# A gated state-space block with a mixture feed-forward: the opening reordered, one transposition and one product put into the next phase

**Trace summary.** How to read it: one execution, slowest core, us unless ns; L and a number is a source line. 1 busy time by engine, 2 the same in 40 slices (tenths; PEclk the granted TensorE clock), 3 DMA queues, 4 the chain that set the end, 5 groups by cost and what they waited for, 6 DMA issues and landing times.

```text
span 592.0 us, 9391 instructions
## 1 busy us (share of the span) xinstructions
PE 516.1 (87%) x3162; PEld 392.7 (66%) x3162; DVE 458.4 (77%) x839; ACT 395.5 (67%) x702; POOL 483.2 (82%) x362
## 2 busy tenths in 40 slices
PE   6658689898985999999969999999699998999686
PEld 2147579767875697769668787677566765676453
DVE  3648799978976999779887999786677878788630
ACT  2366476958773878487946787578579777987321
POOL 0088779979998999979997999699889998888700
PEclk9768899999977999999988999999999999999969
DMA  4198000006520001045220000075000000000000
GB/s 88 40 335 304 2 0 2 37 6 219 172 72 0 2 1 54 0 148 197 90 72 2 19 2 18 6 262 184 19 19 0 19 18 19 19 3 18 19 1 35
DMA packets 17986, 37.29 MB, mean 63 GB/s; under 512 B 5505, under 2 KB 6017, under 8 KB 17938
## 3 DMA queue, kind: packets, MB, share of 16 engines
q1 hardware_dynamic: 17938, 36.69, 17.9%
HBM read 32.23 MB, written 4.46 MB: 62 GB/s over the span
## 4 chain that ended last, share of the span: by engine, by line
PE 52%; POOL 22%; ACT 10%; issue 8%; DVE 5%; DMA 1%; DVEq 0%; POOLq 0%; ACTq 0%; SPq 0%
PE p_s L676 15%; POOL state L504 12%; PE p_y L695 11%; POOL dbu L491 6%; PE p_v L727 5%; PE p_f L718 4%; PE p_tr L644 4%; DVE state L1110 3%; PE p_pr L608 3%; ACT da L895 2%; POOL pair_b L467 2%; PE p_pr L601 1%; PE p_s L601 1%; PE p_pr L619 1%; ACT L847 1%
## 5 line engine op out<-in xcount | busy, mean ns | idle before, releaser
L504 POOL TENSOR_TENSOR state<-state,c_bc 128x1024 f32<-128x1024 f32 (+1 forms) x160 | 307.4, 1929 | 39.4 <-DVE state L1110 36.5
L1110 DVE TENSOR_TENSOR_SCAN state<-da,p_s 128x512 f32<-128x512 f32 (+1 forms) x160 | 175.7, 1105 | 58.3 <-PE p_s L676 54.6
L676 PEld LDWEIGHTS p_s<-pair_b,du_t 128*128 128x128 f32 x1280 | 171.4, 202 | 38.2 <-issue 23.0
L676 PE MATMUL p_s<-pair_b,du_t 128*128 128x128 f32 x1280 | 185.5, 288 | 6.8 <-ACT du_t L853 5.3
L695 PE MATMUL p_y<-ident,state 128*128 128x128 f32 x1024 | 151.7, 277 | 0.5 <-POOL state L504 0.5
L895 ACT ACTIVATE da<-delta,a_neg 128x512 f32<-128x512 f32 (+1 forms) x192 | 120.2, 642 | 25.1 <-DVE state L1110 24.8
L695 PEld LDWEIGHTS p_y<-ident,state 128*128 128x128 f32 x1024 | 121.7, 143 | 20.8 <-issue 18.3
L491 POOL TENSOR_TENSOR dbu<-du,pair_b 128x1024 f32<-128x1024 f32 (+1 forms) x64 | 116.5, 1820 | 0.1
L1110 DVE TENSOR_TENSOR_SCAN state<-p_s,dbu 128x512 f32<-128x512 f32 (+1 forms) x96 | 98.6, 1032 | 1.9 <-POOL dbu L491 1.9
L895 ACT ACTIVATE p_s<-delta,a_neg 128x512 f32<-128x512 f32 (+1 forms) x128 | 73.4, 579 | 38.4 <-DVE state L1110 37.8
L718 PE MATMUL p_f<-u_sb,h_t 128*128 128x512 f32 x112 | 55.2, 595 | 1.5 <-DVE gw L1197 1.5
(11 more groups left out here) (170 smaller groups left out, 624.8 us busy)
## 6 DMA issues: line engine op xcount, KB each, us to landing
c_bc<-bc_rows SPq DMA_DIRECT2D x32, 512.0 KB, 5.9
pair_b<-bc_rows SPq DMA_DIRECT2D x12, 512.0 KB, 5.5
xs<-in_x SPq DMA_DIRECT2D x16, 256.0 KB, 7.4
out<-ot SPq DMA_DIRECT2D x14, 256.0 KB, 2.0
cx<-in_ctx_t SPq DMA_DIRECT2D x4, 512.0 KB, 3.6
u_sb<-in_u_w SPq DMA_DIRECT2D x1, 1024.0 KB, 13.6
v_sb<-in_v_w SPq DMA_DIRECT2D x1, 1024.0 KB, 15.6
out<-state SPq DMA_DIRECT2D x2, 256.0 KB, 2.0
```

The source lines that it names most:

```text
L504: eng.tensor_tensor(pair, pair, c_bc[:, 2 * p:2 * p + 2, c0:c0 + w], ALU.mult).then_inc(po_cs, 1)
L676: mm = eng.matmul(p_s[g % BANKS][:, t * P:(t + 1) * P], du_t[:, f % 2, t, :], diagonals_of(n // 2)[:, n % 2, c0 // P + t, :], start=(t == ...
L1110: eng.tensor_tensor_scan(slot(g)[:, 0:w], decayed, added, first, ALU.mult, ALU.add).then_inc(ve_scan, 1)
```

**Old kernel.**

- time, median of 3 runs: 594.83 us (594.62 to 600.63)
- profiled execution, time: 593.71 us
- profiled execution, span: 592.0 us
- TensorE (PE) busy: 516.1 us, 87%
- GpSimd (POOL) busy: 483.2 us, 82%
- VectorE (DVE) busy: 458.4 us, 77%
- ScalarE (ACT) busy: 395.5 us, 67%
- chain that ended last: PE 52%, POOL 22%, ACT 10%, issue 8%, DVE 5%

**Task.**

```python
x_dbl = einsum('ke,bel->bkl', x_proj_w, u)            # u = silu(conv(in_proj @ ctx) + conv_b)
delta = softplus(einsum('er,brl->bel', dt_proj_w, dt_lo) + dt_proj_b)
state = state * exp(delta * A) + (delta * u) * B      # for each row, 16 states a channel
y = einsum('ben,bn->be', state, C)
x = x + tanh(g_xattn[0]) * swapaxes((y + D * u) * silu(z), 1, 2)     # z = layernorm(x)
...
sc = einsum('bth,sh->bts', h, Wr)                     # h = layernorm(x)
g = softmax(sc) * (mask of the two largest), divided by its sum
hU = einsum('bth,shr->btsr', h, U)
out = einsum('bts,btsr,srh->bth', g, hU, V)
x = x + tanh(g_ffn[0]) * out * (0.9 + 0.2 * gate)     # gate = g @ sigmoid(attr @ Wa)
```

**Modification.** It has three parts.

- The opening. The loads of x for the first two sequences and of U are put ahead of the store and the broadcasts of B and C. TensorE's in-projection of block 4, with ScalarE's and VectorE's part of its convolution, goes behind the projection of delta or into phase 0; each of the four steps of the small projection waits only for its own block of u. VectorE makes the first delta u, and the products with B for states 0 and 1 of phase 0 from a broadcast pair, where GpSimd and TensorE made them; ScalarE copies the turned delta u after the second decay. The statistics of z go from phase 0 to ahead of delta.
- The later first tile. For the tiles T = 0, 4, 8 and 12 the normalised rows and their turn move from state 15 of phase T + 4 to states 0 and 1 of phase T + 5, and GpSimd's scale for them one pair earlier.
- The product with V. The product that stood in phases 7 and 11 (`moved`) is made in states 1 to 3 of phases 8 and 12, with its output copy and store behind it. Phases 8 and 12 then hold two such products.

Some added waits are cut from the diff here.

```diff
-    PE_TILES = [(f, n) for f in range(F) for n in range(NS) if not on_pool(f, n)]
+    def on_dve(f, n):
...
+        return f == 0 and n < 2
...
+    PE_TILES = [(f, n) for f in range(F) for n in range(NS) if not on_pool(f, n) and not on_dve(f, n)]
     POOL_TILES = [(f, p) for f in range(F) for p in pool_pairs(PHASE[f][0])]
-    DIAGONALS = [(b, p) for b in range(B) for p in pe_pairs(b) if not by_act(b, p)]
+    DIAGONALS = [(0, p) for p in pe_pairs(0)[1:] + [0]]
+    DIAGONALS += [(b, p) for b in range(1, B) for p in pe_pairs(b) if not by_act(b, p)]
     by_pe = {tile: i for i, tile in enumerate(PE_TILES)}
...
+    def moved(f):
+        return 6 <= f < SPLIT and f % Q == Q - 1
...
         def broadcasts_of_b(b, p):
-            return sum(p in pool_pairs(a) for a in range(b + 1))
+            return sum(p in pool_pairs(a) for a in range(b + 1)) + (p == 0)
...
+        def wait_for_du(eng, f):
...
+            if f:
+                eng.wait_ge(po_du, f)
+            else:
+                eng.wait_ge(ve_du, 1)
...
                 eng.dma_start(gf[:, :], g_ffn.partition_broadcast(P)).then_inc(s_w, 16)
+            for k in range(Q):
+                load_x(0, k)
             eng.wait_ge(pe_in, Q)
             load_ctx(1)
-            store_bc(0)
-            broadcast_b(0, 2)
-            broadcast_c(0, 0)
-            broadcast_c(0, 1)
-            broadcast_b(0, 5)
-            for p in range(2, 5):
-                broadcast_c(0, p)
-            for k in range(Q):
-                load_x(0, k)
-            for p in range(5, PAIRS):
-                broadcast_c(0, p)
             for k in range(Q):
...
             eng.dma_start(u_sb[:, :, :], u_w.rearrange("(c p) n -> p c n", p=P)).then_inc(s_uv, 16)
+            store_bc(0)
+            broadcast_b(0, 0)
+            broadcast_c(0, 0)
+            broadcast_b(0, 2)
+            broadcast_c(0, 1)
+            broadcast_c(0, 2)
+            broadcast_b(0, 5)
+            for p in range(3, PAIRS):
+                broadcast_c(0, p)
             eng.dma_start(v_sb[:, :, :], v_w.rearrange("(c p) n -> p c n", p=P)).then_inc(s_uv, 16)
...
                     broadcast_b(b + 1, pool_pairs(b + 1)[1])
-                if f >= 6:
+                if f >= 6 and moved(f - 1):
+                    store_out(f - 7)
+                if f >= 6 and not moved(f):
                     store_out(f - 6)
...
-            diagonals(0, 0)
+            scale_of_z(0)
             diagonals(0, 1)
-            times_u(0)
+            diagonals(0, 2)
             times_b(0, pool_pairs(0)[0])
-            for i in range(2, len(pe_pairs(0))):
+            for i in range(3, len(pe_pairs(0))):
                 diagonals(0, i)
...
                 times_c(f, 0)
+                if f == 0:
+                    diagonals(0, 0)
                 if many:
...
                     diagonals(b + 1, 0)
+                if k == 0 and STATS.get(f):
+                    scale_of_f(STATS[f][0])
                 times_c(f, 5)
...
                     times_b(f + 1, pool_pairs(PHASE[f + 1][0])[0])
-                if STATS.get(f):
+                if k and STATS.get(f):
                     scale_of_f(STATS[f][0])
...
                     diagonals(b + 1, 1)
-                if f == 0:
-                    scale_of_z(0)
                 times_c(f, 6)
...
             def small_projection(b, blocks):
-                eng.wait_ge(ve_u, Q * b + Q)
                 for k in blocks:
+                    eng.wait_ge(ve_u, Q * b + Q if b else k + 1)
                     mm = eng.matmul(p_pr[0:BROW + 2 * NS, :], w_small[:, k, :], u[:, (Q * b + k) % U_RING, :],
...
             def turn_du(f):
-                eng.wait_ge(po_du, f + 1)
+                wait_for_du(eng, f)
                 turn("du", f, du[:, :], PHASE[f][3] // P)
...
                 g = NS * f + n
-                if n == 0:
...
             eng.wait_ge(s_first, 16)
-            for q in range(5):
+            for q in range(Q):
                 in_projection(q)
...
             turn_b(0)
+            in_projection(4)
             turn_du(0)
...
                 for n in range(NS):
-                    if not on_pool(f, n):
+                    if (f, n) in by_pe:
                         make_dbu(f, n)
...
                             small_projection(b + 1, range(0, 2))
+                    if n == 1 and mid >= 0 and mid % Q == 0:
+                        turn_h(mid)
                     if n == 2:
...
                         turn_gated(tail)
+                    if moved(f - 1) and 1 <= n < 4:
+                        times_v(f - 7, ([0, 1], [2], [3])[n - 1])
                     if n == 4 and f < LAST:
                         dt_projection(f + 1)
-                    if n == 5 and tail >= 0:
+                    if n == 5 and tail >= 0 and not moved(f):
                         times_v(tail, [0, 1])
...
                             turn_b(b + 1)
-                        if tail >= 0:
+                        if tail >= 0 and not moved(f):
                             times_v(tail, [2])
-                    if n == 7 and tail >= 0:
+                    if n == 7 and tail >= 0 and not moved(f):
                         times_v(tail, [3])
...
                         turn_du(f + 1)
-                    if n == 15 and Q <= f < EARLY + Q:
+                    if n == 15 and Q <= f < EARLY + Q and f % Q:
                         turn_h(f - Q)
...
                     eng.wait_ge(ve_dl, f + 1)
-                if on_pool(f, n):
+                if (f, n) not in by_pe:
                     if g >= BANKS:
...
                     if f >= 6:
-                        eng.wait_ge(ac_out, f - 5)
+                        eng.wait_ge(ac_out, f - 6 if moved(f) else f - 5)
                     eng.activation(p_v[:, 0:w], source, ACT.Tanh, bias=zr[:, b % 2, 1, k:k + 1],
...
                 if T < EARLY:
-                    eng.wait_ge(ve_sz, T + 6)
+                    eng.wait_ge(ve_sz, T + 7 if moved(T + 6) else T + 6)
+                    if moved(T + 5):
+                        eng.wait_ge(ac_out, T)
                 else:
...
             tanh_v(Q - 1)
-            conv_first(4)
+            eng.wait_ge(s_second, 16 * 6)
+            eng.activation(a_neg[:, :, :], a_neg[:, :, :], ACT.Exp).then_inc(ac_k, 1)
+            eng.wait_ge(s_w, 16 * 5)
+            eng.activation(gx[:, :], gx[:, :], ACT.Tanh).then_inc(ac_k, 1)
...
             copy_b(0)
-            eng.wait_ge(s_second, 16 * 6)
-            eng.activation(a_neg[:, :, :], a_neg[:, :, :], ACT.Exp).then_inc(ac_k, 1)
             softplus(0, 2)
-            copy_du(0)
             eng.wait_ge(ve_k, 4)
...
                     if f == 0 and n == 1:
+                        copy_du(0)
+                        conv_first(4)
+                    if f == 0 and n == 5:
                         tanh_v(4)
-                    if f == 0 and n == 3:
-                        eng.wait_ge(s_w, 16 * 5)
-                        eng.activation(gx[:, :], gx[:, :], ACT.Tanh).then_inc(ac_k, 1)
-                        eng.activation(gf[:, :], gf[:, :], ACT.Tanh).then_inc(ac_k, 1)
+                    if f == 0 and n == 4:
                         eng.wait_ge(pe_k, 1)
                         eng.activation(aw[:, :], p_y_rows[:, 0:S], ACT.Exp, scale=-1.0).then_inc(ac_k, 1)
-                    if n == 1 and mid >= 0:
+                    if n == 0 and mid >= 0 and mid % Q == 0:
+                        normed(mid)
+                    if n == (1 if mid % Q else 2) and mid >= 0:
                         copy_h(mid)
+                    if n == 1 and moved(f - 1):
+                        place_residual(f - 7)
                     if n == 3:
...
                             copy_sz(f - 1)
-                        if tail >= 0:
+                        if tail >= 0 and not moved(f) and not moved(f - 1):
                             place_residual(tail)
+                    if n == 4 and moved(f - 1):
+                        copy_out(f - 7)
+                        place_residual(tail)
                     if n == 5:
...
                     if n == 10:
-                        if tail >= 0:
+                        if tail >= 0 and not moved(f):
                             copy_out(tail)
...
                             tanh_v(f + 5)
-                        if Q <= f < EARLY + Q:
+                        if Q <= f < EARLY + Q and f % Q:
                             normed(f - Q)
...
                 g = NS * f + n
-                if on_pool(f, n):
+                if on_dve(f, n):
+                    eng.wait_ge(ve_dbu, n + 1)
+                    decayed, added = p_s[g % BANKS][:, :], dbu[:, 1, n, :]
+                elif on_pool(f, n):
                     i = by_pool[f, n // 2]
...
+            def first_dbu(n):
+                if n == 0:
+                    eng.wait_ge(s_bbc[0], 16)
+                eng.tensor_tensor(dbu[:, 1, n, :], du[:, :], rows_of_b(0)[:, n, :], ALU.mult).then_inc(ve_dbu, 1)
...
```

(46 more changed lines are left out.)

**After the run.** Run time went down by 4.5%.

The changed kernel takes 570.20 us (median of 4 runs, 567.53 to 571.28), the kernel before 595.12 us beside it: a ratio of 0.9554, with a 95% interval of 0.9488 to 0.9621. It is faster by 24.9 us. The profiled execution took 571.28 us and its span is 569.6 us, 22.4 us less than before.

The account below looks back on a forecast made before the run. It took the opening as a chain without overlap and GpSimd as setting the pace in phases 8 and 12. Gains of 6.5 + 5 + 3 = 14.5 us gave about 581 us, range 574 to 588.5.

Parts of the forecast that it names:

- The opening: From the start to the first scan at 38.40: 6 to 7 us sooner, nearly all reaching the end; 6.5 in the sum.
- the first: In the opening: block 4's in-projection, 3.78 us, leaves its place ahead of the small projection, so delta comes about 3.8 us sooner.
- the second: From delta to the first scan: three VectorE operations, 2.1 us plus hand-over, replace a 5.3 us path; about 3 us more.
- The later tile: Behind phases 4, 8, 12 and 16: removes TensorE's waits for h, counted at 1 to 1.5 us each, 5 us in all.
- The move of the product with V: From phases 7 and 11 into spare TensorE time of phases 8 and 12: 1.5 us per turn, 3 us gained.
- The strongest rival: GpSimd carries phases 8 and 12, doubled products delay its scans, first C products come late: gains cancel, 596 us; no separate chance.

**Why the gain was forecast at little more than half its size.**

The direction was right. 581 us were forecast, with a range down to 574, and 570.2 were measured. The main cause of the measured gain is that two kinds of waits went. ScalarE no longer waits 8.81 us in phase 0 for the scale of z: with that scale and its statistics alone put back, the kernel took 578.4 us instead of 570.2 (568.7 measured again). And TensorE no longer waits for the rows h of every fourth row tile: with these put back alone, it took 577.3 us.

**The opening was mis-sized: 6.5 us forecast, 11.3 us measured.** The forecast followed the chain to the first scan and then said that the scans of phase 0 would run as before. That step failed. Phase 0 held a wait of its own, 8.81 us of ScalarE for the scale of z (its row in the old trace stands at 66.29 us), made too late in GpSimd's list from statistics that came late in VectorE's, and everything behind it in ScalarE's list waited too, the copy that TensorE needed for phase 1 among it (4.63 us). With the scale of z alone put back into phase 0, the delta of phase 2 started 9.0 of its 11.3 us later again; with the scale of z put ahead in the old kernel, that took 585.7 us against 593.3. The forecast had no term for the scale of z.

**Of the two terms that were counted in the opening, the first came out small, the second as forecast.** The product that left the place ahead of the small projection was to give its whole 3.8 us; delta came 1.56 us sooner. From the start of delta to the first scan, 3 us were to go, and 3.15 went (6.01 to 2.86 us). In the first term, the last four matmuls of the small projection alone took 3.67 us, where all eight had taken 4.64 us, and the two of the projection of delta took 2.1 us for 1.1. The granted clock of those stretches, in the windows of the kernel before and of the kernel after:

```profile
18.50:22.30 3.80, 3.75 (x5) 1.22 (x5) 3.14 (x6) 0.60 (x1) 0.00 (x0) 0.50 0.00 0
22.30:26.90 4.60, 4.60 (x9) 1.25 (x8) 2.33 (x4) 0.78 (x1) 0.00 (x0) 0.78 0.00 0
```

```profile
14.40:20.80 6.40, 2.12 (x4) 0.38 (x4) 6.22 (x10) 2.51 (x5) 0.00 (x0) 0.90 1.02 374
20.80:24.50 3.70, 3.67 (x4) 0.75 (x4) 3.37 (x10) 0.35 (x3) 0.00 (x0) 0.50 0.59 223
```

Before, the block 4 product ran at 0.50 (1.2 GHz) right ahead of the small projection, and the clock rose to 2.4 GHz within the latter. After, TensorE is busy 2.12 of 6.40 us ahead of it and the rest runs at 0.50. By the Trainium skill, "TensorE: Matmul & The Clock Gate", section "Part 1: The HAM clock gate", the array's clock is gated to half by how busy the engine has lately been; the trace agrees, at 0.50 after that stretch. But with this very opening another execution, of the kernel that differs only in leaving the product with V in its phase, kept the full clock. Its four matmuls took 1.93 us and its delta came at 27.83, 4.56 us sooner than before:

```profile
20.50 1.93 PE L636 MATMUL p_pr<-u,w_small 128*64 128x512 f32 x4 [1.75 <-DVE u L1116]
```

```profile
20.80:24.50 3.70, 2.87 (x11) 0.78 (x10) 3.29 (x11) 0.80 (x3) 0.00 (x0) 1.00 0.57 206
```

Over five executions with this opening delta started at 27.83 to 30.83 us. So the 1.56 us belong to one execution, and how much of the 3.8 us comes back varies with the clock that the execution is granted. Whether the removed product had been raising the clock for the next one is not shown. The earlier first scan (5.3 us in the kernel with the scale of z put back) left 2.3 us at phase 2 as long as that scale was late.

**The later tile was mis-sized: 5 us forecast.** With the rows h normalised and turned in the old place, and all else of the change kept, the kernel took 577.3 us, 7.1 us more (8.5 against the second measurement). Without the move of the product with V the later tile is worth about 16 us: 5.4, 6.5, 4.0 and 0.8 us at the four turns, behind phases 4, 8, 12 and 16, less 0.8 us at the end of the kernel. The waits for h there had been 6.52, 4.58, 4.29 and 2.29 us. The forecast took only 1 to 1.5 us of each, since GpSimd was busy 31.65 of 32 us of phase 8. That reading failed. GpSimd did not set the pace by its amount of work; what TensorE waited for was two small operations in GpSimd's list, as in phase 0. In the kernel before, VectorE had the statistics ready at 299.7 us, and GpSimd had the scale of h at 308.5. ScalarE waited 5.19 us for it, TensorE then for h, and behind that VectorE's scan and GpSimd's own product with C waited in turn:

```profile
299.61 0.13 DVE L1147 TENSOR_SCALAR fmv<-fmv 128x1 f32<-128x1 f32 x1
...
308.49 0.81 ACT L931 ACTIVATE h<-x,fr 128x512 f32<-128x512 f32 x1 [5.19 <-POOL fr L529]
...
310.26 1.91 PE L676 MATMUL p_s<-pair_b,du_t 128*128 128x128 f32 x8
...
312.21 1.22 DVE L1110 TENSOR_TENSOR_SCAN state<-da,p_s 128x512 f32<-128x512 f32 x1 [3.40 <-PE p_s L676]
...
315.99 2.36 POOL L504 TENSOR_TENSOR state<-state,c_bc 128x1024 f32<-128x1024 f32 x1 [2.90 <-DVE state L1110]
```

The change makes that scale one pair earlier and turns h later; which of the two does how much was not tested apart.

Behind phase 8 the gain, 6.5 us, is even more than the wait of 4.58 us. A part of it is the clock, which fell with the wait. The windows of the kernel before, the idle 4.6 us and what follows:

```profile
304.70:309.30 4.60, 0.07 (x1) 0.00 (x0) 4.08 (x8) 0.81 (x2) 4.50 (x5) 0.82 0.00 0
309.30:314.90 5.60, 5.55 (x28) 5.55 (x29) 1.43 (x2) 3.15 (x5) 3.79 (x2) 0.54 0.00 0
```

The first product behind the wait took 1.91 us where the warm ones take 1.06. At the three other turns less came back than the wait was long.

**The move of the product with V had the wrong sign: 3 us of gain forecast, 3.9 us of loss measured.** The forecast took 4.2 us to spare in phase 8 from a window over the whole phase, and noted that part of it was the wait for h. It was all of it. The stretch of phase 8 into which the product went was full already (TensorE busy 28.74 of 28.74 us), and the next held the idle time that the later tile had taken. With the product left in its phase and everything else of the change kept, the kernel took 564.9 us against 568.7. The sign depends on the later tile: with h turned in the old place, the stretches around phases 7 to 9 and 11 to 13 were 4.2 and 2.0 us shorter than before with the product moved. The two gains were added up, and they are two ways to use the same idle time.

The direction of the total is no luck, its size partly is: two large terms hid gain, at the scale of z and at the tile, and the third hid a loss. The strongest rival had the doubled products and late broadcasts cancel the gain, at 596 us. The doubled products cost the 3.9 us above. The broadcasts cost nothing that shows: GpSimd did wait 4.48 us for the broadcast pair of B before its first product, but VectorE's first scan that uses this product, at 40.42 us, has no wait in its row:

```profile
35.55 2.36 POOL L517 TENSOR_TENSOR dbu<-du,pair_b 128x1024 f32<-128x1024 f32 x1 [4.48 <-DMA pair_b<-bc_rows]
...
40.42 1.22 DVE L1160 TENSOR_TENSOR_SCAN state<-p_s,dbu 128x512 f32<-128x512 f32 x1
```

**What to carry to other kernels.**

When a diff moves a small operation in one engine's list, look in the old trace for the longest single wait that it ended, and then for what stood behind the waiter in its list: 8.8 us of ScalarE's waiting for four small statistics and six tiny operations outweighed the whole reordered opening. Before counting idle time as room for work, cut the window finely enough to see where in it the idle time lies, and let each idle stretch be spent once: here two repairs drew on the same wait of 4.6 us, and the better one alone beats both. A GpSimd that is busy all through a stretch need not set the pace by its amount of work; look at what the others wait for in its list, and whether it waits itself afterwards.

**What the runs showed of the hardware.**

- In the kernel before, the granted clock was 0.66, 0.54 and 0.70 in the 5.6 us behind TensorE's waits of 6.52, 4.58 and 4.29 us, and 1.00 in the 4.0 us behind that of 2.29 us. Behind the wait of 4.58 us a product of eight matmuls took 1.91 us in place of 1.06.
- The same code can meet either clock: behind the same idle stretch of 1.75 us, the same four matmuls of 512 columns took 3.67 us at a clock of 0.50 in one execution and 1.93 us at 1.00 in another.
- The product of delta and u, 128 x 512, took 0.69 us on VectorE and 1.26 us on GpSimd.
